# Transformer layer with ternary feed-forward weights: landing places, output-weight loads, layernorm accumulators and feed-forward order changed

### Which function is being tuned?

```python
x = x + attn(layernorm(x))          # x: (4, 2048, 2048) f32, 16 heads of 128, causal softmax,
                                    # qkv weights (2048, 6144), output weights (2048, 2048)
def absmean_quant(w):
    scale = mean(abs(w))
    return sign(w) * (abs(w) >= 0.7 * scale)
def ffn(x, w1, b1, w2, b2):         # w1 (8192, 2048), w2 (2048, 8192)
    h = gelu(x @ absmean_quant(w1).T + b1, approximate=False)
    return h @ absmean_quant(w2).T + b2
x = x + ffn(layernorm(x), ...)      # no affine in either layernorm, eps 1e-5
```

### Which lines change?

Six things, for both kinds of core unless said otherwise. Token tiles get 7 (late) or 6 (early) landing places in place of 3, the second and third tile wait for the tile ahead and not for value weights, and group 1 of the value weights is issued two tiles later. On early cores nine of the sixteen output-weight tiles are loaded during attention (`under`), two with the last head and five after it; the residuals of part 0 are issued by SyncE after the last projection of keys and queries, and waited for by fours. Layernorm accumulators exist twice, and its subtractions and multiplications take two rows of channels in one instruction. Early cores take a weight sum in attention in two halves. The tables for sums and weight tiles in stage C are others. The early feed-forward begins with six row blocks part by part in place of four.

```diff
 Late:
-    CQ = {3: ["w"], 5: ["w"], 8: ["s"], 11: ["s"], 14: ["s"], 17: ["s"], 24: ["w"], 26: ["w"], 30: ["w"], 31: ["w"]}
-    SUM_D = 2.25
+    CQ = {3: ["w"], 5: ["w"], 8: ["s"], 9: ["s"], 10: ["s"], 11: ["s"], 12: ["s"], 13: ["s"], 14: ["s"], 15: ["s"],
+          17: ["w"], 18: ["w"], 20: ["s"], 22: ["s"], 24: ["s"], 26: ["s"], 28: ["w"], 29: ["w"]}
+    QV = {5: 1, 7: 1, 19: 1, 20: 1}
+    QL = 2
+    SUM_D = 2.75
+    NXB, SROT = 7, 2
+    S1 = 1
 Early:
-    SUM_REL = [[10, 44, 76], [10, 58]]
-    CQ = {0: ["s"], 1: ["s"], 2: ["s"], 3: ["s"], 4: ["s"], 5: ["s"], 18: ["w"], 22: ["w"], 36: ["w"], 38: ["w"],
-          45: ["w"], 47: ["w"]}
+    SUM_REL = [[10, 26, 44, 60, 76, 92], [10, 34, 58, 82]]
+    SUM_HALF = True
+    CQ = {0: ["s"], 1: ["s"], 2: ["s"], 3: ["s"], 4: ["s"], 5: ["s"], 15: ["w"], 16: ["w"], 17: ["w"], 29: ["w"],
+          33: ["w"], 34: ["w"]}
+    QV = {16: 1, 17: 1, 18: 1, 31: 1, 35: 1, 36: 1}
+    QL = 0
-    FIRST = [(fc, p) for fc in range(4) for p in range(2)] + [(fc, 2) for fc in range(4)]
-    STRETCH = 4
+    NXB, SROT = 6, 0
+    S1 = 2
+    FIRST = [(fc, p) for p in range(3) for fc in range(6)]
+    STRETCH = 6
 sync_program:
+                    if C.EARLY and (kind, i) == ("s", C.SUMS_A + C.NSUM_B + 3):
+                        q.wait_ge(sem["qmm"], 6 * H)
+                        for j in range(16):
+                            q.dma_start(out=L.x2s(j, 0), in_=xtr[j, :, 0:W[0]]).then_inc(sem[f"rh{j // 4}"], 16)
...
                     if n in (1, 2):
-                        q.wait_ge(sem["wv00" if n == 1 else "wv02"], 16)
+                        q.wait_ge(sem[f"st{n - 1}"], C.STV[n - 1])
+                    if n == 3:
+                        q.wait_ge(sem["wv03"], 16)
 gpsimd_program:
                         if g == 1:
-                            gp.wait_ge(sem["xn"], 3 + p)
+                            gp.wait_ge(sem["xn"], 5 + p)
...
+                under = {1: (0, 0), 2: (1, 0), 3: (2, 0), 4: (3, 1), 6: (4, 3), 8: (5, 5), 10: (6, 7), 11: (7, 8),
+                         13: (8, 10)}
...
+                    if C.EARLY and PER * H + 2 <= m < PER * H + 2 + 7 * 5 and (m - PER * H - 2) % 7 == 0:
+                        j = 11 + (m - PER * H - 2) // 7
+                        if j == 11:
+                            gp.wait_ge(sem["qmm"], 6 * H)
+                        wo_load(j)
...
+                    if C.EARLY and m % PER == 45 and m // PER in under:
+                        j, head = under[m // PER]
+                        gp.wait_ge(sem["av"], NCH * (head + 1) if j >= 3 else 1)
+                        wo_load(j)
 op_evict (the second part no longer waits for the sums of the first):
-                    elif j == 15:
-                        v.wait_ge(sem["rl"], 16)
                     else:
-                        v.wait_ge(sem["rh"], 15 * 16)
+                        v.wait_ge(sem[f"rh{j // 4}"], 64)
...
-                        if j == 1 and p >= 1:
-                            v.wait_ge(sem["stm"], 2 * p - 1)
+                        if j == 1 and p >= 2:
+                            v.wait_ge(sem["stm"], 2 * p - 3)
 layernorm, two rows of channels at a time:
-                    x2 = L.x2s(dc, p)[:, 0:w]
-                    v.tensor_tensor(out=x2, in0=x2, in1=L.mean[:, 0:w], op=ALU.subtract).then_inc(sem["nsb"], 1)
+                    x2 = L.x2pair(e, p)
+                    v.tensor_tensor(out=x2, in0=x2, in1=L.mean[:, 0:W[p]].unsqueeze(1).broadcast_to([128, 2, W[p]]),
+                                    op=ALU.subtract).then_inc(sem["nsb"], 1)
...
+                    if p >= 0 and i == 1:
+                        ln2_mean(p)
                     if p >= 0 and i == 2:
-                        ln2_mean(p)
-                    if p >= 0 and i == 3:
                         ln2_var(p)
                         ln2_sub(p, 0)
-                        ln2_sub(p, 1)
-                    if p >= 0 and 4 <= i < 15:
-                        ln2_steps(p, 16 * (i - 4) // 11, 16 * (i - 3) // 11)
+                    if p >= 0 and 3 <= i < 11:
+                        ln2_step(p, i - 3)
 tensor_program, feed-forward:
-                    if f < 2 and p < lp:
-                        t.wait_ge(sem["nrm"], 16 * (p + 1))
...
-                        if (fc, p) == (0, lp):
-                            t.wait_ge(sem["nrm"], 16 * lp + dc + 1)
+                        if fc == 0 and dc % 2 == 0:
+                            t.wait_ge(sem["nrm"], 8 * p + dc // 2 + 1)
```

More of the change, by code:

```diff
@@ L193, in plan @@
     C.NC = 16 * C.NPT
-    C.NSUM_B = sum(len(C.SUM_REL[h % 2]) for h in range(H))
+    C.NSUM_B = sum(len(C.SUM_REL[h % 2]) for h in range(H)) // (2 if C.SUM_HALF else 1)
     C.NSUM_C = sum(x == "s" for v in C.CQ.values() for x in v)
@@ L233, in plan @@
     C.STS, C.STV, C.STP = [], [], []
-    held, count = {}, {0: 16, 1: 0, 2: 0}
+    held, count = {}, {b: 16 if b == 0 else 0 for b in range(7)}
     for n in range(len(out)):
-        b = n % 3 if n < two else (n - two) % 2
+        if n < nk:
+            b = n % C.NXB
+        else:
+            b = (n - nk + C.SROT) % 3 if n < two else (n - two) % 2
         count[b] += 16
@@ L264 @@
     plan(_C)
-SEMS = (["cld", "idl", "trl", "one"] + [f"bv{i}" for i in range(4)] + [f"st{i}" for i in range(3)]
+SEMS = (["cld", "idl", "trl", "one"] + [f"bv{i}" for i in range(4)] + [f"st{i}" for i in range(7)]
         + [f"wv{b}{p}" for b in range(2) for p in range(4)]
@@ L382, in wq @@
         def wq(k):
-            if k < 30:
+            if k < 6:
+                o = early6[k]
+            elif k < 30:
                 o = six[k % 6]
@@ L532, in gpsimd_program @@
                         gp.wait_ge(sem["qmm"], 6 * (H - 1))
-                        for j in range(2):
-                            gp.dma_start(out=L.wob(j), in_=wor[j]).then_inc(sem[f"wo{j}"], 16)
-                    if PER * H + 2 <= m < PER * H + 2 + 7 * 14 and (m - PER * H - 2) % 7 == 0:
+                        for j in ((9, 10) if C.EARLY else (0, 1)):
+                            wo_load(j)
[4 more added lines that the diff above has]
+                        wo_load(j)
+                    if not C.EARLY and PER * H + 2 <= m < PER * H + 2 + 7 * 14 and (m - PER * H - 2) % 7 == 0:
                         j = 2 + (m - PER * H - 2) // 7
@@ L538, in gpsimd_program @@
                             gp.wait_ge(sem["qmm"], 6 * H)
-                        gp.dma_start(out=L.wob(j), in_=wor[j]).then_inc(sem[f"wo{j}"], 16)
+                        wo_load(j)
                     if m - C.MASK_D in C.S_AT and C.MASKN[C.S_AT[m - C.MASK_D] % NCH]:
                         mask(C.S_AT[m - C.MASK_D])
-                    if m % PER == 45 and 3 <= m // PER <= H:
+                    if C.EARLY and m % PER == 45 and m // PER in under:
+                        j, head = under[m // PER]
+                        gp.wait_ge(sem["av"], NCH * (head + 1) if j >= 3 else 1)
+                        wo_load(j)
+                    if not C.EARLY and m % PER == 45 and 3 <= m // PER <= H:
                         resid0(nr)
                         nr += 1
-                for j in range(nr, 16):
-                    resid0(j)
+                if not C.EARLY:
+                    for j in range(nr, 16):
+                        resid0(j)
                 for n in range(NC):
@@ L596, in v_evict @@
                                     op=ALU.add).then_inc(sem["vev"], 1)
-                stats(0)
-                norm1(0)
-                stats(1)
+                for i in range(3):
+                    stats(i)
+                    norm1(i)
+                stats(3)
                 nv = 0
-                for i in range(NK):
-                    if i >= 1:
+                for i in range(2, NK):
+                    if i >= 3:
                         if i + 1 < NK:
@@ L706, in thr_a @@
                     v.wait_ge(sem["sm"], p0 + 64)
+                    if C.SUM_HALF and p0 == 0:
+                        v.tensor_add(out=pacc[:, C.SUMS_A:C.SUMS_A + C.NSUM_B],
+                                     in0=pacc[:, C.SUMS_A:C.SUMS_A + C.NSUM_B], in1=pacc2[:, 0:C.NSUM_B]
+                                     ).then_inc(sem["hs"], 1)
+                        v.wait_ge(sem["hs"], 1)
                     for lv in [32, 16, 8, 4, 2, 1]:
@@ L828, in ln2_mul, with ln2_step @@
                                     ).then_inc(sem["nrm"], 1)
[L830 to L834, removed]
+                def ln2_step(p, e):
+                    if e + 1 < 8:
+                        ln2_sub(p, e + 1)
+                    ln2_mul(p, e)
                 nw = 0
@@ L853, in vector_program @@
                         thr_c(1, 2, 7)
[L854 to L857, removed]
+                    for _ in range(C.QV.get(n, 0)):
+                        quant(nw)
+                        nw += 1
+                for _ in range(C.QL):
+                    quant(nw)
+                    nw += 1
                 for f in range(NF):
```

(23 more changed lines are left out.)

115 lines of the change are left out of this document (72 added, 43 removed).

### What does the profiler show before the change?

How to read it: one execution, slowest core, us unless ns; L and a number is a source line. 1 busy time by engine, 2 the same in 40 slices (tenths; PEclk the granted TensorE clock), 3 DMA queues, 4 the chain that set the end, 5 groups by cost and what they waited for, 6 DMA issues and landing times.

```text
span 1787.1 us, 29342 instructions; the slowest of 8 cores (1741.6 to 1787.1 us)
## 1 busy us (share of the span) xinstructions
PE 1657.0 (93%) x9960; PEld 968.9 (54%) x9960; DVE 797.3 (45%) x1163; ACT 883.3 (49%) x1144; POOL 187.9 (11%) x325
## 2 busy tenths in 40 slices
PE   3899999999998588969999999999999999999998
PEld 1444555555554244536666666665566666666664
DVE  3422477777777349783332223323343333332431
ACT  2433677777776322257777777764432212222220
POOL 0010022222224144310000000000000000000000
PEclk7899999999999799989999999999999999999999
DMA  7889865665557964337888788872464546354540
GB/s 174 211 207 266 241 170 152 173 155 159 162 152 155 195 221 154 114 131 276 305 304 295 278 296 285 306 283 95 153 231 164 199 136 215 133 198 165 178 161 29
DMA packets 66600, 351.83 MB, mean 197 GB/s; under 512 B 8208, under 2 KB 19088, under 8 KB 32656
## 3 DMA queue, kind: packets, MB, share of 16 engines
q1 hardware_dynamic: 38160, 277.37, 44.2%
q0 software_dynamic: 13888, 46.67, 14.3%
q10 hardware_dynamic: 14400, 25.83, 4.5%
HBM read 365.04 MB, written 18.87 MB: 215 GB/s over the span
## 4 chain that ended last, share of the span: by engine, by line
PE 79%; DVE 6%; DMA 5%; issue 5%; ACT 3%; POOL 1%; DVEq 0%; ACTq 0%; POOLq 0%; SPq 0%
PE ps L1348 28%; PE ps L1338 27%; PE ps L1163 10%; PE ps L1139 6%; PE ps L1241 4%; DMA AR<-xg 2%; PE ps L1182 2%; DMA AR<-xtr 1%; DVE AR L827 1%; PE ps L1198 1%; ACT AR L964 1%; ACT AR L926 1%; DMA AR<-wvr 1%; DVE AR L816 1%; PE ps L1207 1%
## 5 line engine op out<-in xcount | busy, mean ns | idle before, releaser
L1338 PE MATMUL ps<-AR 128*128 128x384 bf16 x3072 | 502.0, 327 | 17.5 <-DVE AR L827 17.2
L731 DVE SCALAR_TENSOR_TENSOR AR<-AR,small 128x2048 bf16<-128x2048 f32 x128 | 299.7, 2350 | 457.6 <-ACT AR L1024 457.3
L1348 PE MATMUL ps<-AR 128*128 128x384 bf16 x3072 | 499.4, 326 | 0.1
L1024 ACT ACTIVATE AR<-AR,small 128x2048 bf16<-128x2048 f32 x128 | 256.2, 2002 | 381.7 <-DMA AR<-w 374.8
L1338 PEld LDWEIGHTS ps<-AR 128*128 128x128 bf16 x3072 | 300.7, 98 | 218.1 <-issue 20.5
L1348 PEld LDWEIGHTS ps<-AR 128*128 128x128 bf16 x3072 | 300.6, 98 | 198.9 <-issue 0.4
L1163 PE MATMUL ps<-AR 128*128 128x384 bf16 x1536 | 300.6, 326 | 0.9 <-DVE AR L594 0.9
L926 ACT ACTIVATE AR<-AR 128x2048 f32<-128x2048 f32 x128 | 244.1, 1907 | 112.9 <-DMA AR<-w 81.5
L1163 PEld LDWEIGHTS ps<-AR 128*128 128x128 bf16 x1536 | 148.4, 98 | 91.5 <-issue 1.4
L964 ACT ACTIVATE AR<-ps,small 128x384 bf16<-128x384 f32 x240 | 133.9, 576 | 59.1 <-PE ps L1198 31.6
L1241 PE MATMUL ps<-AR 128*128 128x384 bf16 x768 | 137.2, 339 | 20.1 <-DVE AR L778 20.1
(11 more groups left out here) (84 smaller groups left out, 859.3 us busy)
## 6 DMA issues: line engine op xcount, KB each, us to landing
AR<-w SPq DMA_DIRECT2D x256, 1024.0 KB, 6.7
AR<-wkq POOLq DMA_DIRECT2D x32, 512.0 KB, 11.0
x2d<-AR POOLq DMA_DIRECT2D x48, 192.0 KB, 3.1
AR<-x2d ACTq DMA_DIRECT2D x16, 576.0 KB, 6.4
y<-AR ACTq DMA_DIRECT2D x48, 192.0 KB, 4.0
AR<-wvr POOLq DMA_DIRECT2D x16, 512.0 KB, 11.7
AR<-xg SPq DMA_DIRECT2D x8, 1024.0 KB, 10.8
AR<-wor POOLq DMA_DIRECT2D x16, 512.0 KB, 18.5
```

Of the source, the lines that this page charges most:

```text
L731: inst = v.scalar_tensor_tensor(out=buf, in0=stg(n)[:, o:o + buf.shape[1]], scalar=TC[1 if k < 64 else 2], in1=buf, op0=ALU.is_ge, op1=ALU ...
L1024: inst = s.activation(out=buf, in_=stg(n)[:, o:o + buf.shape[1]], func=AF.Sign, scale=SGN_S, bias=TB[1 if k < 64 else 2])
L1338: inst = t.matmul(bank(fbank(f))[:, 0:w], wcol(fc, dc), L.x2n(dc, p), start=(dc == 0), stop=(dc == 15))
L1348: inst = t.matmul(bank(NPT * (j % (8 // NPT)) + p)[:, 0:W[p]], wcol(64 + 4 * j + q, c), L.hg(16 * q + c, p), start=(q == 0 and c == 0), st ...
```

### How fast was the old version?

| | |
|---|---|
| device time, median of 3 | 1793.08 us |
| the profiled execution | 1788.64 us, span of its slowest core 1787.1 us |
| spans of the early cores 0 to 3 | 1786.6, 1781.3, 1780.8, 1787.1 us, granted clock 0.972 to 0.979 |
| spans of the late cores 4 to 7 | 1752.3, 1748.3, 1741.6, 1751.1 us, granted clock 0.980 to 0.985 |
| busy on the slowest core | TensorE 1657.0 us (93%), VectorE 797.3, ScalarE 883.3, GpSimd 187.9 us |
| feed-forward matmuls, 128x384 | L1338 (first) 502.0 us busy for 3072, L1348 (second) 499.4 us for 3072 |
| the residual eviction L778 on core 3, 580 to 830 us | waited 27.4 us for TensorE, 17.4 us for arrivals of `xtr` |
| the longest waits of TensorE on core 4 (late) | L1127 for L586 41.6 us, L1338 for L827 14.9 us, L1241 for L778 10.0 us |

### Did it help?

New time over old: 0.9657, so faster.

The changed kernel takes 0.9657 of the time before, with a 95% interval of 0.9625 to 0.9688. That is some 61 us off 1792.84 us, the median of four runs of the kernel before. The changed kernel took 1734.31 and 1730.24 us; in two more runs the early cores had a mean granted clock of only 0.87 to 0.93, so the plain median of all four, 1783.21 us, is left aside.

The account below looks back on a forecast made before the run. The prediction took the early cores, about 35 us behind the late ones, to set the time, with TensorE doing the bulk and standing still where the change acts. Its terms summed to 50 us, 1793 to 1743 us, range 1716 to 1769.

Parts of the forecast that it names:

- Residuals and output weights: End of attention, 20.1 us eviction wait: nine weight loads under attention and residuals on another queue take about 18 us off.
- The head: Token tiles at the start: three landing places hold the stream back, so 8 us off; most of the 31.7 us wait stays.
- The clock elsewhere: From 760 to 820 us: a granted clock of 0.86 that falls less often gives some 5 us.
- Halved weight sums: Attention: halving the weight sums gives perhaps 3 us.
- The feed-forward order: Wait of 16.6 us at L1338 loses about 10: twelve instead of eight groups of about 2.6 us precede the last part.
- Second accumulators: Wait of 8.8 us at L1292 shrinks by about 6, as a second accumulator pair lets the next part's sums start.
- Paired layernorm operations: Layernorm on VectorE: pairs move the same elements, so nothing is counted for them.
- Late cores: At 1752 us in the profile, they lose about 20 by head and layernorm and do not overtake the early cores.
- The way to 1800 us: Delayed value-weight group, residual loads and long layernorm steps open new waits, late projection gets eight more sums: about 1800 us.

### Why was the prediction right, and where it was not?

The forecast was 1743 us, 50 us faster, with a range of 1716 to 1769; the changed kernel took 1730 and 1734 us, some 61 us faster (ratio 0.9657). The direction and two of the places were right, but several terms were wrong in size, and they made up for one another. That the total came so near is in part luck.

**The main cause.** TensorE of the slower, early cores stood still in three places before the feed-forward. The change makes the attention stage 18 to 22 us shorter on these cores, the passage from attention to the feed-forward 13 to 24 us, and the head 11 to 18 us. Each was shown by putting that part alone back:

- With the weight sums of the attention stage whole again, the kernel took 0.9774 of before in place of 0.9657 (21 us on that chip), and the attention stage of core 3 went from 354.6 back to 376.5 us (377.0 before).
- With the output-weight and residual loads of early cores late again, it took 0.9766 (20 us), and the stage from the end of attention to the feed-forward went from 173.5 back to 197.4 us (197.4 before).
- With three landing places and the old order of loading, it took 1742 us where the changed kernel's ratio gives 1727.5 (15 us), and the values stage ended at 178 to 187 us again in place of 169 to 170.

These sum to some 55 of the 61 us. All three are taken against the same ratio, which is known to 5.6 us either way, so the sum is no proof that nothing else matters. The new tables for sums and weight tiles in the projection were not put back alone.

**Residuals and output weights, forecast 18 us: right in place and size.** The wait at the first eviction fell from 20.1 to 2.9 us on core 3. A residual issued by GpSimd behind fourteen weight loads took 27.0 us to land, and on SyncE's queue, with five such loads left, 17.4. The two halves of this part, fewer late weight loads and another queue, were not tried apart. The Trainium skill, page "DMA: Bandwidth & Descriptors", section "Queues, rings and completion order", says that a DMA engine takes the queues it has work for in turn, packet by packet. By that, a load on a queue of its own need not wait until another queue is empty. The 17.4 against 27.0 us fit this, though fewer weight loads were under way as well.

**The head, forecast 8 us by more landing places for token tiles: right in mechanism, too small.** The stage became 14.9 us shorter on core 3. The transposes' wait fell from 31.7 to 20.2 us, 11.5 us. What I left out of the term was TensorE's clock: from 40 to 90 us the granted clock was 0.86 before, with stops between the tiles, and 1.00 after, and TensorE was busy 3.7 us less for the same matmuls of the stage (141.3 against 145.0 us). Places and order of loading were put back together, so which of them does more stays open.

**The clock elsewhere, forecast 5 us: not measured by itself.** In the first 60 us of the feed-forward on core 3 the granted clock was 0.86 before and 0.94 after. Over the whole run TensorE is busy 9.1 us less on core 3 (1647.9 us) and 3.8 us less on core 0 (1654.0 us), the head's share included.

**Halved weight sums, forecast "perhaps 3 us": the largest miss, 22.4 us measured.** I had asked for the waits of the head and of the stretch after 540 us and never for those of attention. They stood in the trace: 14 waits of 9.3 us in total at the score bounds and 16 of 8.1 at the scores, none over 1.0 us, each behind an exponential of some 0.6 us on ScalarE. For 16 of the 30 a weight sum of 1.9 us ran directly ahead of that exponential; the other 14 go and come back with the sums, by a way that is not shown. After the halving 0.5 us of them is left. Some 5 us of the 22.4 are not waits but less busy time of TensorE, whose cause stays open.

**The feed-forward order, forecast 10 us: wrong.** With the old order put back alone the kernel took 0.9625 of before, no slower and by the trace faster: the first half of the feed-forward was 510 us on every early core and 517 to 518 with the new order (521 to 523 before). Two steps failed. First, I took the wait of 16.6 us for one on the last part of the layernorm. It came after one group of the feed-forward, so it was on the part before, and groups put ahead of the last part were no remedy for it. It went with the old order in place as well: VectorE's last eviction begins 10 and not 19 us after the start of the feed-forward, and the feed-forward takes the multiplied rows as they come. Part of that backlog is still paid, as TensorE now waits 6.1 us there for the layernorm sums of the last part.

Second, I did not ask what the order does to the stream of weight tiles. The slot of a weight tile is free again when all parts have used the tile, which for the first is after thirteen groups with the new order and after nine with the old. From 25 to 50 us after the start of the feed-forward the early cores move 180 to 201 GB/s in place of 248 to 252. They are then 2 to 3 MB behind after 200 us, ScalarE meets tiles that have not landed, and TensorE waits 5.0 to 7.6 us for its gelu in the middle of the stage. With each sum tile of that stage read in half, and the new order kept, this middle wait was gone and the half took 510 us. So it takes both, the new order and a stream at its full 290 GB/s. Whether more landing places would do the same was not tried.

**Second accumulators, forecast 6 us off a wait of 8.8: right in place, too large, the cause open.** The wait of 8.8 us for the sums of part 1 is gone on core 3, and the waits for second sums grew from 4.5 to 8.7 us, so that 4.6 us remain, and 2.1 to 4.6 us on the four early cores. The first sums are also asked for one output tile later than before, and neither was put back alone. The new wait of 6.1 us in the feed-forward has the same form and is another one.

**Paired layernorm operations, counted as nothing: wrong.** A subtraction and a multiplication of two rows took 970 and 1354 ns. With single rows, in a kernel that differs besides only in the order of the feed-forward, one row took 722 and 667. Their busy time on core 3 is 62.7 us against 55.6, so the 24 pairs save VectorE 7 us. Against the kernel with the old order alone, single rows made the wait for the multiplies 5.1 us in place of 1.5, and the projection and the first half of the feed-forward together 7.3 to 9.5 us longer on all four early cores. The whole times differ by less than their intervals (0.9647 and 0.9625).

**Late cores, forecast 20 us less and not to overtake: the second is right.** They fell by 22 to 38 us, to 1714 to 1720 us: 14 to 21 us in the head and some 20 us in the projection, of which the first half of the feed-forward took 3 to 10 us back. With early cores at 1722 to 1733 us little more can be had from the early side alone. The way to 1800 us that I had named did not open; the wait of core 3 for value weights went only from 4.9 to 5.5 us.

### What carries over to other kernels?

- A long instruction on an engine that also feeds TensorE costs a little at every turn. Sum its small waits over the whole stage. Here 30 waits of at most 1.0 us at the matmuls of the score bounds and the scores were worth as much as the single wait of 20.1 us, and cutting the instruction in two removed them.
- A wait names a line, not the tile. Look at when it happens and how many groups ran before it, then decide what the fix must bring forward. Here one wait of 16.6 us was on another part than the line suggested, and 8.8 and 6.1 us at the same matmul, before and after, were two different waits.
- Before changing an order at the start of a stage, look when it frees its first buffers. Here the stream of weight tiles was 2 to 3 MB behind after 200 us with the new order, and waits of 5.0 to 7.6 us came later in the stage.

### What did the runs show of the hardware?

- A VectorE multiply of 384 columns, both inputs in SBUF and a bf16 result, took 0.55 us by itself and 1.6 us when GpSimd's addition (1.0 us) ran beside it. In the kernel before, each eviction at the end of the projection brought one such meeting:

```profile
751.50 1.61 DVE L827 TENSOR_TENSOR AR<-AR 128x384 bf16<-128x384 f32 x1
751.68 1.01 POOL L560 TENSOR_TENSOR AR<-AR 128x384 f32<-128x384 f32 x1
753.03 0.55 DVE L816 TENSOR_TENSOR AR<-AR 128x384 f32<-128x384 f32 x1
753.50 0.55 DVE L827 TENSOR_TENSOR AR<-AR 128x384 bf16<-128x384 f32 x1
```

  The paired multiply of 768 columns took 0.95 us alone and 1.75 beside the addition, so the loss per meeting is 1.1 us for 384 columns and 0.8 for 768. The Trainium skill, page "SBUF — State Buffer", section "Who interferes with whom", has VectorE instructions with two SBUF inputs contend with GpSimd instructions that read SBUF, over a port pair that one of them holds at a time. These rows agree: the multiply is 1.06 us longer, and the addition lasts 1.01 us.
- From 940 to 1140 us, with all eight cores in the feed-forward and reading the same weights, core 3 moved 290 GB/s with TensorE busy throughout, core 0 moved 293 and core 4, a late one, 270. Core 3 had 266 GB/s in the stretch in which TensorE stood still.
